# Loading the feed-forward weights during the last tail, and one z product moved behind the y products

### What is the reference?

```python
xn  = layernorm(x)
# mixer (Mamba2 form): 16 heads of 128, state 64
zxbcdt = einsum('bld,od->blo', layernorm(xn), l2norm(in_proj_w)) * D**-0.5
z, xBC, dt_raw = zxbcdt[..., :2048], zxbcdt[..., 2048:4224], zxbcdt[..., 4224:]
xBC = silu(causal_conv4(xBC) + conv_b)            # x, B, C
y   = chunked_scan(x, softplus(dt_raw + dt_bias), -exp(A_log), B, C) + D_h * x
g   = y * silu(z)
g   = g * rsqrt(mean(g**2) + eps) * rms_w
mix = einsum('bld,od->blo', g, l2norm(out_proj_w))
# feed-forward: every operand quantised to FP4 in blocks of 16 and back
h   = silu(fp4(xn) @ fp4(w_gate).T) * (fp4(xn) @ fp4(w_up).T)
out = x + mix + fp4(h) @ fp4(w_down).T
```

### Which lines change?

The tiles `wnt` and `xhT` now live through all stages, and the feed-forward weights take their places: `wgt` and three slices of `wut` lie in `wnt`, two slices in the two `xhT`, and only the sixth slice of `wut` has a tile of its own. The first input block `xq[0]` lies in `wnt` too. SyncE issues the loads of slices 0 and 1 and of `xq[0]` at step NP + 1, once the last z product is done, and those of slices 2 to 5 between the loads of `res` in the last tail. The sixth slice of `wut` is loaded at the start of the third stage, and the load of `wdt` waits for it. The ring of the first stage has 7 buffers in place of 8. In steps with `i % 8 == 2`, TensorE does the second z product after `rep` and the second y product, and not before them.

```diff
--- before.py
+++ after.py
@@ -227,7 +227,7 @@
     NR = NFT + KD
 
     c_zero, c_ld, c_one, i_ld = sem("c_zero"), sem("c_ld"), sem("c_one"), sem("i_ld")
-    NB, LAG = 8, 8
+    NB, LAG = 7, 8
     r_ld = [sem(f"r_ld{i}") for i in range(NB)]
     r_sq, r_mx, r_ln, r_rn, r_bf = (
         sem("r_sq"), sem("r_mx"), sem("r_ln"), sem("r_rn"), sem("r_bf"))
@@ -236,9 +236,22 @@
     cx_mm, cx_ok, a_exp, k_ok = sem("cx_mm"), sem("cx_ok"), sem("a_exp"), sem("k_ok")
     dg_ok, dg_st, wx_ok, z_ones = sem("dg_ok"), sem("dg_st"), sem("wx_ok"), sem("z_ones")
 
+    wnt = sbt("wnt", [128, KD * FP], BF16)
+    xhT = [sbt(f"xhT{i}", [128, KD * TILE], BF16) for i in range(2)]
+    NI = len(ISLS)
+    gu_ld = [sem(f"gu_ld{i}") for i in range(NI)]
+    xq_ld = [sem(f"xq_ld{i}") for i in range(3)]
+    UP_AT = {0: KD * FFI, 1: KD * (FFI + 512), 3: KD * (FFI + 1024)}
+    XQ_AT = KD * (FFI + 1024 + 256)
+    wgt_k = wnt[:, 0:KD * FFI].rearrange("p (k n) -> p k n", k=KD)
+    wuc = {c: wnt[:, o:o + KD * (ISLS[c][1] - ISLS[c][0])].rearrange("p (k n) -> p k n", k=KD)
+           for c, o in UP_AT.items()}
+    wuc[2], wuc[4] = (xhT[i][:].rearrange("p (k n) -> p k n", k=KD) for i in range(2))
     with ExitStack() as stk:
         sb = lambda name, shape, dt=F32: stk.enter_context(nc.sbuf_tensor(name, shape, dt))
-        wnt = sb("wnt", [128, KD * FP], BF16)
         wot = sb("wot", [128, H * 1024], BF16)
         cx = sb("cx", [128, NFT])
         convb = sb("convb", [128, NCT])
@@ -504,7 +517,6 @@
         w_st = [sem("w_st0"), sem("w_st1")]
 
         gbuf = sb("gbuf", [128, H * TILE], BF16)
-        xhT = [sb(f"xhT{i}", [128, KD * TILE], BF16) for i in range(2)]
         ub = [sb(f"ub{i}", [128, D]) for i in range(2)]
         res = [sb(f"res{i}", [128, 512]) for i in range(3)]
         xnqs = [sb(f"xnqs{i}", [128, D], BF16) for i in range(2)]
@@ -723,6 +735,13 @@
                         sync.wait_ge(bc_mm, T)
                     sync.dma_start(out=dgb[:], in_=dg_s[16]).then_inc(db_ld, 16)
 
+                def ffn_load(c):
+                    i0, i1 = ISLS[c]
+                    sync.dma_start(out=wgt_k[:, :, i0:i1], in_=wgT_v[:, :, i0:i1]
+                                   ).then_inc(gu_ld[c], 16)
+                    if c < 5:
+                        sync.dma_start(out=wuc[c], in_=wuT_v[:, :, i0:i1]).then_inc(gu_ld[c], 16)
                 u_load(0, 0)
                 u_load(0, 1)
                 w_load(0, 0)
@@ -754,10 +773,23 @@
                                         res_load(to, n)
                             if m < 2 and T < NT:
                                 u_load(T, 2 + m)
+                            if i == NP + 2:
+                                ffn_load(2 + m)
                     for n in w_second(i):
                         w_load(n, i)
                     for n in w_first(i + 1):
                         w_load(n, i + 1)
+                    if i == NP + 1:
+                        sync.wait_ge(z_mm, 2 * NP)
+                        for b in range(2):
+                            sync.wait_ge(w_st[b], 16 * 44)
+                        sync.wait_ge(xq_st[0], 16)
+                        ffn_load(0)
+                        sync.dma_start(out=wnt[:, XQ_AT:XQ_AT + D], in_=xnq_v[0]
+                                       ).then_inc(xq_ld[0], 16)
+                        ffn_load(1)
 
             @block.gpsimd
             def a_gpsimd(gpsimd):
@@ -1077,11 +1109,15 @@
                         qd_turn(T, 3)
                     for n in w_second(i - 1):
                         w_turn(n)
+                    if 0 <= p2 < NP and i % 8 != 2:
+                        z_in(p2, 1)
                     if 0 <= p2 < NP:
-                        z_in(p2, 1)
                         rep(p2)
                     if 0 <= p3 < NP:
                         y_out(p3, 1)
+                    if 0 <= p2 < NP and i % 8 == 2:
+                        z_in(p2, 1)
                     if i % 8 == 4 and T < NT:
                         bc_in(T)
                     if 0 <= p2 < NP:
@@ -1693,10 +1729,7 @@
 
 
     NM = 4 * NT
-    NI = len(ISLS)
-    gu_ld = [sem(f"gu_ld{i}") for i in range(NI)]
     dn_ld = [sem(f"dn_ld{i}") for i in range(2)]
-    xq_ld = [sem(f"xq_ld{i}") for i in range(3)]
     pt_ld = [sem(f"pt_ld{i}") for i in range(3)]
     out_st = [sem(f"out_st{i}") for i in range(3)]
     gt_mm, up_mm, gs_ok, hb_ok = sem("gt_mm"), sem("up_mm"), sem("gs_ok"), sem("hb_ok")
@@ -1704,18 +1737,15 @@
 
     with ExitStack() as stk:
         sb3 = lambda name, shape, dt=F32: stk.enter_context(nc.sbuf_tensor(name, shape, dt))
-        wgt = sb3("wgt", [128, KD * FFI], BF16)
-        wut = sb3("wut", [128, KD * FFI], BF16)
+        wuc[5] = sb3("wut5", [128, KD * 512], BF16)[:].rearrange("p (k n) -> p k n", k=KD)
         wdt = sb3("wdt", [128, KFI * D], BF16)
 
-        wgt_k = wgt[:].rearrange("p (k n) -> p k n", k=KD)
-        wut_k = wut[:].rearrange("p (k n) -> p k n", k=KD)
         p_g = [stk.enter_context(nc.psum_tensor(f"p_g{i}", [128, 512], F32)) for i in range(2)]
         p_u = [stk.enter_context(nc.psum_tensor(f"p_u{i}", [128, 512], F32)) for i in range(2)]
         p_d = [stk.enter_context(nc.psum_tensor(f"p_d{i}", [128, 512], F32)) for i in range(2)]
         p_h = [stk.enter_context(nc.psum_tensor(f"p_h{i}", [128, 512], BF16)) for i in range(2)]
         qh = Quant(stk, "qh", 512, 8 * NT)
-        xq = [sb3(f"xq{i}", [128, D], BF16) for i in range(3)]
+        xq = [wnt[:, XQ_AT:XQ_AT + D]] + [sb3(f"xq{i}", [128, D], BF16)[:] for i in (1, 2)]
         gs = [sb3(f"gs{i}", [128, 512]) for i in range(3)]
         hb = [sb3(f"hb{i}", [128, 512]) for i in range(2)]
         hq = [sb3(f"hq{i}", [128, 512], BF16) for i in range(3)]
@@ -1726,24 +1756,20 @@
 
             @block.gpsimd
             def ffn_gpsimd(gpsimd):
+                gpsimd.wait_ge(gu_ld[5], 32)
                 for i0, i1 in ((0, KFI // 2), (KFI // 2, KFI)):
                     gpsimd.dma_start(out=wdt[:, i0 * D:i1 * D],
                                      in_=wdT_s[:, i0 * D:i1 * D]).then_inc(dn_ld[i0 // 11], 16)
 
             @block.sync
             def ffn_sync(sync):
-                for c, (i0, i1) in enumerate(ISLS):
-                    sync.dma_start(out=wgt_k[:, :, i0:i1], in_=wgT_v[:, :, i0:i1]
-                                   ).then_inc(gu_ld[c], 16)
-                    if c == 0:
-                        sync.dma_start(out=xq[0][:], in_=xnq_v[0]).then_inc(xq_ld[0], 16)
                 for m in range(-2, NM):
                     n = m + 2
                     if n < NM:
                         if n >= 3:
                             sync.wait_ge(up_mm, NI * (n - 2))
                         if n:
-                            sync.dma_start(out=xq[n % 3][:], in_=xnq_v[n]
+                            sync.dma_start(out=xq[n % 3], in_=xnq_v[n]
                                            ).then_inc(xq_ld[n % 3], 16)
                         if n >= 3:
                             sync.wait_ge(out_st[n % 3], 16 * (n // 3))
@@ -1772,7 +1798,7 @@
                         for k in range(KD):
                             i = tensor.matmul(p_g[g % 2][:, 0:i1 - i0],
                                               x[:, k * 128:(k + 1) * 128],
-                                              wgt[:, k * FFI + i0: k * FFI + i1],
+                                              wgt_k[:, k, i0:i1],
                                               start=(k == 0), stop=(k == KD - 1))
                         i.then_inc(gt_mm)
                         if g >= 2:
@@ -1780,7 +1806,7 @@
                         for k in range(KD):
                             i = tensor.matmul(p_u[g % 2][:, 0:i1 - i0],
                                               x[:, k * 128:(k + 1) * 128],
-                                              wut[:, k * FFI + i0: k * FFI + i1],
+                                              wuc[c][:, k, :],
                                               start=(k == 0), stop=(k == KD - 1))
                         i.then_inc(up_mm)
                     if c == 3 and m >= 1:
@@ -1811,9 +1837,8 @@
 
             @block.scalar
             def ffn_scalar(scalar):
-                for c, (i0, i1) in enumerate(ISLS):
-                    scalar.dma_start(out=wut_k[:, :, i0:i1], in_=wuT_v[:, :, i0:i1]
-                                     ).then_inc(gu_ld[c], 16)
+                i0, i1 = ISLS[5]
+                scalar.dma_start(out=wuc[5], in_=wuT_v[:, :, i0:i1]).then_inc(gu_ld[5], 16)
                 load_act_set(SET_SILU)
                 for g in range(NM * NI + 3):
                     if g < NM * NI:
```

### What does the profiler show before the change?

How to read it: one execution, slowest core, us unless ns; L and a number is a source line. 1 busy time by engine, 2 the same in 40 slices (tenths; PEclk the granted TensorE clock), 3 DMA queues, 4 the chain that set the end, 5 groups by cost and what they waited for, 6 DMA issues and landing times. The chain is left out here.

```text
span 4820.8 us, 94987 instructions; the slowest of 8 cores (4800.9 to 4820.8 us)
## 1 busy us (share of the span) xinstructions
PE 4328.0 (90%) x27504; PEld 2239.1 (46%) x27504; DVE 3405.9 (71%) x8190; ACT 2255.9 (47%) x3622; POOL 367.9 (8%) x688
## 2 busy tenths in 40 slices
PE   3479889989998989898989959999999999999999
PEld 3234444444444444444444424555555555555554
DVE  6677787878777877787778626666666666666665
ACT  6466666666666666666666412222222222222222
POOL 4101111101111111011111100000000000000000
PEclk9989999999999999999999979999999999999999
DMA  7212222222231223122212233111111111111111
GB/s 212 79 54 92 83 76 78 96 72 80 85 93 59 92 79 96 53 94 81 91 54 83 67 120 114 45 45 45 45 45 45 45 45 45 45 45 45 45 45 36
DMA packets 165573, 342.61 MB, mean 71 GB/s; under 512 B 26560, under 2 KB 76992, under 8 KB 163792
## 3 DMA queue, kind: packets, MB, share of 16 engines
q1 hardware_dynamic: 135760, 255.25, 16.9%
q0 software_dynamic: 23072, 75.52, 4.6%
q10 hardware_dynamic: 6240, 5.77, 0.4%
HBM read 230.95 MB, written 103.42 MB: 69 GB/s over the span
## 5 line engine op out<-in xcount | busy, mean ns | idle before, releaser
L896 PE MATMUL mm<-xhT,wnt 128*128 128x512 bf16 (+1 forms) x4352 | 1053.0, 388 | 0.0
L1773 PE MATMUL p_g<-wgt,xq 128*128 128x512 bf16 (+1 forms) x3072 | 674.4, 363 | 49.5 <-DMA xq<-s_xnq 41.0
L1833 ACT COPY hqT<-p_h 128x512 bf16<-128x512 bf16 (+1 forms) x384 | 211.4, 551 | 1050.9 <-PE p_h L1808 1050.9
L1781 PE MATMUL p_u<-wut,xq 128*128 128x512 bf16 (+1 forms) x3072 | 673.0, 362 | 0.0
L896 PEld LDWEIGHTS mm<-xhT,wnt 128*128 128x128 bf16 (+1 forms) x4352 | 413.8, 100 | 452.1 <-issue 39.8
L1795 PE MATMUL p_d<-wdt,hqT 128*128 128x512 bf16 x2816 | 620.9, 380 | 0.9 <-ACT hqT L1833 0.9
L1845 DVE TENSOR_TENSOR hb<-p_u,gs 128x512 f32<-128x512 f32 (+1 forms) x384 | 247.5, 644 | 380.0 <-PE p_u L1781 326.9
L863 PE MATMUL mm<-wot,gbuf 128*128 128x512 bf16 x2048 | 460.6, 379 | 0.0
L1781 PEld LDWEIGHTS p_u<-wut,xq 128*128 128x128 bf16 x3072 | 301.1, 98 | 310.0 <-issue 3.6
L1795 PEld LDWEIGHTS p_d<-wdt,hqT 128*128 128x128 bf16 x2816 | 276.0, 98 | 321.8 <-issue 4.7
L1773 PEld LDWEIGHTS p_g<-wgt,xq 128*128 128x128 bf16 x3072 | 284.9, 98 | 284.4 <-issue 54.9
(11 more groups left out here) (173 smaller groups left out, 6082.4 us busy)
## 6 DMA issues: line engine op xcount, KB each, us to landing
ub<-u SPq DMA_DIRECT2D x64, 512.0 KB, 4.5
dg<-s_dg SPq DMA_DIRECT2D x128, 256.0 KB, 2.8
res<-u SPq DMA_DIRECT2D x128, 256.0 KB, 3.4
s_part<-res POOLq DMA_DIRECT2D x128, 256.0 KB, 3.2
ptb<-s_part SPq DMA_DIRECT2D x64, 512.0 KB, 3.2
out<-ptb SPq DMA_DIRECT2D x64, 512.0 KB, 2.9
wld<-in_proj_w SPq DMA_DIRECT2D x33, 512.0 KB, 5.9
s_xnq<-xnqs POOLq DMA_DIRECT2D x64, 256.0 KB, 3.4
```

The source lines that it names most:

```text
L896: i = tensor.matmul(ps[0:rows, :], wnt_k[:, k, ft * 128: ft * 128 + rows], xhT[T % 2][:, k * TILE:(k + 1) * TILE], start=(k == 0), stop=(k ...
L1773: i = tensor.matmul(p_g[g % 2][:, 0:i1 - i0], x[:, k * 128:(k + 1) * 128], wgt[:, k * FFI + i0: k * FFI + i1], start=(k == 0), stop=(k == ...
L1781: i = tensor.matmul(p_u[g % 2][:, 0:i1 - i0], x[:, k * 128:(k + 1) * 128], wut[:, k * FFI + i0: k * FFI + i1], start=(k == 0), stop=(k == ...
```

### What were the times without the change?

| | before |
|---|---|
| time, median of 3 runs | 4824.46 us (4817.38 to 5396.39) |
| the profiled execution: time, span | 4822.49 us, 4820.8 us |
| busy in the span: PE, DVE, ACT, POOL | 4328.0, 3405.9, 2255.9, 367.9 us |
| 300 to 2800 us: PE busy, mean granted clock | 2246.47 of 2500 us, 0.97 |
| 2849 to 2920 us: PE busy, mean granted clock, DMA share | 21.86 of 71 us, 0.64, 0.85 |
| 3000 to 4821 us: PE busy, mean granted clock | 1810.93 of 1821 us, 1.00 |

### What happened to the run time?

New time over old: 0.9918, so faster.

The changed kernel took 4786.75 us (median of four executions, as for the kernel before; 4773.79 at the lowest) against 4824.46 us (4817.38 at the lowest): a ratio of 0.9918 with a 95% interval of [0.9889, 0.9947], or 40 us less (4824.46 x 0.0082); the medians that this ratio compares are 4784.78 and 4824.46 us.

A forecast was written before the change was run, and what follows sets the result against it. The prediction took TensorE to bound the kernel at both places the change touches, where it waits. Its terms, 40 + 14 - 6 = 48 us, took 4824 to 4776 us, range 4758 to 4798 us.

The forecast's parts named there:

- the border of the second and third stage: Between stages two and three: TensorE's idle time for inputs, slice waits and half clock go, about 40 us in all.
- the z product: Before each tail: moved behind the y product, it fills TensorE's 1.5 us wait for the last gate, 14 us in all.
- 6 us given back: Losses: 3 us for slices sharing the last tail's load queue, 3 us for the first stage's shorter weight ring, both estimates.
- the gap: Start of stage three: with weights and inputs already in SBUF, the first product starts near 2857.5 us, saving 32 us.
- sharing the last tail with the weight slices: Last tail of stage two: slices share the queue with its loads, which costs 3 us, an estimate.
- slice waits: Third stage: TensorE's waits for weight slices, 6.1 us, should go.
- a second spell at half clock: Third stage: products behind the 4.88 us slice wait, with the group after, regain full clock, some 2.5 us.
- The shorter ring: First stage: weight ring one buffer shorter, where its longest wait was 10.4 us, costs 3 us, an estimate.
- The way to the other side: Tails: slices delay `res` loads, later z eviction delays ScalarE; both gains go, time 4830 us; no separate chance given.

### Why was the prediction right, with two terms off?

**What was forecast.** A gain of 48 us to 4776 us: about 40 us at the border of the second and third stage, 14 us from the z product, 6 us given back. The measured gain is 40 us by the ratio of times and 42 us by the mean spans. The direction, the causes and the size hold. That the total came out nearer than its terms is partly luck: the time between the last out_proj product and the first feed-forward product ("the gap") gained 6.5 us less than forecast and the z product 4 us less, while the rest of the third stage gained 3 us more.

**The main cause.** The kernel was faster because TensorE no longer waits for the feed-forward weights at the start of the third stage. With the weights loaded during the last tail, into places that in_proj's weights had left, the gap fell from 39.7 to 17.2 us, and the stage behind it became 11.5 us shorter: 34 of the 42 us. A kernel with this part alone showed both (18.6 us, and 1893.2 us for the stage, where the kernel before had 39.3 and 1905.3 on the same four cores). Some 10 us are the z product's; alone it shortened the stretch from the first to the last squares from 2407 to 2399 us. The first squares came 2.8 us later.

**The gap was mis-sized by 6.5 us.** The step read: with weights in place the first product starts at once when the third stage's block starts, which saves 32 us, and sharing the last tail with the weight slices costs 3, an estimate with no row behind it. The first half is right. With slices 2 to 5 left out of the tail the gap was 9.3 us, 32 us less than the 41.3 of the one core that the forecast was read from (30.4 less than the mean of 39.7). The second half was far too small: with these slices in the tail the gap was 17.2 us, so their price was 7.9 us. The last `res` load stood behind a pair of 1 MB slice loads on its queue and landed in 12.0 us, where such loads took 2.6 to 3.0 us without the slices (core 0 of each kernel); VectorE waited 7.83 us for it, and the block ended that much later. Another queue did not lower the price: with the slices on ScalarE's queue the last `res` load took 8.0 us, but the last store then travelled beside the slices and took 5.6 us in place of 2.3, and the gap was 16.8 us where the changed kernel had 17.5 on the same four cores. So the price belongs to the slices' bytes in that stretch, and order in the queue only moves it from one transfer to the next. The Trainium skill, "DMA: Bandwidth & Descriptors", section "Issuing engines are not separate DMA queues", says that DMAs from any issuing engine end up on the same DMA engines and interleave; the trace agrees as to the gap (16.8 against 17.5 us), though the single load did gain from the other queue (8.0 against 12.0 us).

**The rest of the third stage gave more than forecast.** 8.6 us were put down for slice waits (6.1) and a second spell at half clock (2.5); the stage lost 11.5. The kernel before waited 4.1 to 9.5 us for slices, by core, 7.4 on the mean, so the one core that was read lay below the mean. Half clock cost the stage 6.0 us before and 2.6 after (the stretch times one minus its mean granted clock, mean of 8 cores), so 3.4 us went there in place of 2.5. Waits for ScalarE, about 1 us on the mean, which three cores of the kernel before show and none after, make up the rest.

**The z product: right mechanism, a little less.** 14 us were forecast, 10 measured. The wait ahead of the squares went from 24.2 to 1.8 us as foreseen, but TensorE now waits 0.87 us for ScalarE's first `xh` in each tail (11 to 13 us in all). The forecast allowed for the tail's own waits to eat part; they ate half. Starting ScalarE's normalisation 1.9 us earlier, by moving four of its activations behind it, did not bring it back: the wait for `xh` went, but VectorE then waited 13.3 us (13 tails of one core) for `rst`, a scale that its next addition needs and that ScalarE finished no earlier, and TensorE's wait for VectorE's `qd` rose by 10.6 us. So in that kernel ScalarE's work ahead of `rst` held the tail; how close VectorE's own chain stands behind it was not tested.

**The shorter ring cost nothing that can be shown.** 3 us were put down for 7 buffers in place of 8. The first squares came 2.8 us later, but with 8 buffers and the z product moved they came as late (407.6 us). TensorE's waits for the ring's weights were 78.8 us on the mean of 8 cores with 7 buffers, 78.8 in that kernel with 8, and 77.3 in the kernel before; the longest was 9.7 to 11.3 us, by core, where it had been 10.4 to 12.4. What made the first squares later stays open.

**The way to the other side** named the two things that did happen: `res` held back behind the slices on SyncE's queue, and ScalarE's tail starting late. They took 8 and about 12 us, and not the whole gain.

### What carries over to other kernels?

Weights of the next stage can be loaded under the end of this one, but count that stretch's other small transfers: here a load on the same queue waited behind the slices, and with the slices on another queue the last store waited beside them. The last store of the stage sets when the next begins, so ask what it costs to have all bytes through by then. Here 8 us of price bought 20 us in the stage behind. When a wait ahead of a stage is taken away, look at which engine's chain the stage waits for next, and expect a part of the wait back; moving work about on that engine helps only if nothing else that is waited for lands behind the moved work.

### What was not expected of the hardware?

On one queue the loads landed strictly in the order of issue: none of the 20 loads around the last tail overtook another, on any of the 8 cores. With 6 MB of them on another engine's queue a 256 KB load did land ahead of a 1 MB load issued 1.5 us before it (8.0 us to landing in place of 12.0), and yet the stage ended no sooner (a gap of 16.8 against 17.5 us).

TensorE ran a group at full clock behind an idle time of 3.34 us (1.89 us for eight products, granted clock 1.00), but at half clock behind 5.35 us (3.57 us, 0.50). The idle time alone does not tell, however: on another core of the same execution, products behind 3.42 us of idle time ran at a granted clock of 0.50.
